# Two-layer transformer on one core: layer norms in groups of four tiles beside the attention loops, one block for feed-forward, second norm and values, rounded integer weights, an early store

## The chip, the cores and the metric

The kernel runs on one core of a Trainium2 chip. The metric is the device time of one execution in microseconds (us). In a profile TensorE is PE (its weight loads are PEld), VectorE is DVE, ScalarE is ACT, GpSimd is POOL and SyncE, which issues the DMAs, is SP.

## What is computed

Input `x` is 2 batches of 1024 tokens of 128 features, all float32. Four sublayers follow each other; each adds to `x` what it makes of the layer norm of `x`:

```python
x = x + L0_attn(layernorm(x))   # 16 key heads, 32 query heads of 64, ALiBi bias, causal softmax
x = x + L0_ffn(layernorm(x))    # h = silu(x Wg) * (x Wu); h Wd; weights are int32 / 127, hidden 384
x = x + L1_attn(layernorm(x))   # 16 heads of 64, causal, bias bo
x = x + L1_ffn(layernorm(x))    # 8 experts, top 2; an expert chosen more than 320 times is dropped whole
```

With 2048 tokens and two choices each, the 8 experts are chosen 512 times in the mean, so that for the inputs drawn here every expert is over its 320 places and the last sublayer adds nothing. The kernel finds that out at run time.

## The kernel before

The 2048 tokens are 16 tiles of 128 (`NT`), held in SBUF as `core.x` all the time. The program is a row of blocks. A block gives each engine its own list of instructions; engines meet by semaphores inside it and by a barrier between blocks. No list is made by a planner: each is written out by hand, and an engine works its list strictly in that order, waits included. The blocks:

1. `attention_layer`, first block: layer norm (`Norm`), its transposed result split into a rounded part `xh` and the rest `xl` (both fp32r), and the values of all heads, `V = norm(x) Wv`, as three fp32r products (L750 to L752) per half tile into the two score banks `core.S`; ACT moves one half out (L726), DVE the other (L713). In the second layer DVE at last adds `bo` to all of `x` (L716).
2. `attention_layer`, second block, the loop (`Attention.tensor`, `scalar`, `vector`, `gpsimd`): steps `s` over query tiles, 256 in layer 0 and 128 in layer 1, and ten steps more (`LAG + 7`) to drain. Each step makes the scores of a pair of heads (L452), takes their maxima on DVE (L592), the exponentials on ACT (L536), divides on POOL by the row sums (L398) and, three steps late, turns the probabilities on PE (L469), which ACT and DVE move out of PSUM (L545, L603). `values` (L484) multiplies them by `V`, four tiles of queries (a "q") at a time, and `out` (L497) by the output weights; `add` (L621) adds the result to four tiles of `x`. The sums of the last four q, on tiles 0 to 3, 4 to 7, 8 to 11 and 12 to 15, come at steps n-6, n, n+2 and n+8, so three groups of four tiles of `x` are complete before the last values are multiplied.
3. `feed_forward`: the layer norm again, then the int32 weights are made float32 and scaled by 1/127 on POOL (L815), turned on PE (L822), moved by ACT (L860). Gate and up products are plain float32 (L846, L848), in 12 units of 512 tokens by 128 hidden features over two pairs of banks; ACT makes silu (L867), DVE the product (L886), and after each three units come 12 down products (L834) and an addition to `x` (L876).
4. and 5. The two blocks of `attention_layer` for layer 1.
6. `mixture`: layer norm in float32 (`exact=True`), logits of 8 experts (L949), a chain of small DVE operations that picks the top two and counts them, up to `any_kept` (L1015). 7. `experts`: every engine loads `any_kept` and skips the block. 8. `store` (L1133): one DMA of `x` to the output, then SP waits for it.

`Norm` before: DVE sums four tiles (L119) and makes the negative means (L123), ACT takes `Square` with accumulation tile by tile (L175), DVE makes the variances (L129), ACT the root (L169), DVE one step of Newton's method on its reciprocal (L137 to L141) and the normed tiles (L145), PE turns four at a time (L197), ACT rounds (L187), DVE takes the rest (L153). Roots and scales come in halves of eight tiles:

```python
var(0)
for half in range(2):
    scale(half)            # L137-L141, then 8 tiles by L145
    if not self.exact:
        rest(2 * half)
        rest(2 * half + 1)
```

## Time and profile before

| | us |
|---|---|
| median of 3 runs | 1569.62 (1569.52 to 1570.94) |
| the profiled execution | 1569.77 |
| its span, first to last instruction | 1568.0 |
| PE busy | 1457.2 (93%) |
| DVE busy | 1145.4 (73%) |
| ACT busy | 1089.5 (69%) |
| POOL busy | 613.6 (39%) |

Granted TensorE clock: 0.974 of full speed in the mean. The DMA queues moved 10.99 MB.

Two kinds of view are used. A row by windows gives for a stretch of the span its length, the busy time of each engine (with its number of instructions), the granted clock, the share of the DMA engines and GB/s. A row of the timeline gives the start in us, the duration, engine, line, operation, output <- input, the number merged into the row and, in brackets, how long the engine idled before it and for whom. A float32 product shows as two matmul instructions (x2), an fp32r product as one.

### The profile page before, as it was taken

The page shows a single profiled execution, that of the slowest core. Times are in us where ns is not written, and L with a number is a line of the kernel's source. Part 1 is how long each engine was busy: PE and PEld are TensorE (multiplying, and loading weights), DVE is VectorE, ACT ScalarE, POOL GpSimd, SP SyncE. Part 2 cuts the span into 40 slices and gives each one's busy share as a digit, 9 for nine tenths or more (in the row PEclk, how much of TensorE's full clock was granted, in tenths as well). Part 3 has the DMA queues.
Part 4 walks back from the last instruction along what each step waited for, and adds up shares of the span by engine and source line. Part 5 has one row for each costly group of instructions (what it writes and reads, how often), then busy time and mean ns, then how long its engine had stood idle before and what let it go on. Part 6 is the DMA issues. An engine that isn't in the chain of part 4 may idle for free. (4 is left out here: it accounts for less than half of the span.)

```text
span 1568.0 us, 39035 instructions
## 1 busy us (share of the span) xinstructions
PE 1457.2 (93%) x14462; PEld 982.6 (63%) x14462; DVE 1145.4 (73%) x3007; ACT 1089.5 (69%) x2610; POOL 613.6 (39%) x868
## 2 busy tenths in 40 slices
PE   5899999999999999999999997868999999999993
PEld 4666666666666666666666664555666666666652
DVE  4677777777777777777777775357777777777764
ACT  4777777777777777777777775246777777777753
POOL 2244444444444444444444442013444444444430
PEclk9999999999999999999999998979999999999995
DMA  1000000000000000000000000000000000000000
GB/s 50 5 2 7 6 2 7 7 1 7 7 1 7 7 5 3 6 7 2 7 7 1 4 2 16 1 23 5 1 7 7 2 6 7 2 7 3 1 2 28
DMA packets 19440, 10.99 MB, mean 7 GB/s; under 512 B 7849, under 2 KB 18994, under 8 KB 19250
## 3 DMA queue, kind: packets, MB, share of 16 engines
q1 hardware_dynamic: 19250, 8.47, 2.0%
q8 instruction: 118, 1.93, 0.5%
q14 instruction: 72, 0.59, 0.1%
HBM read 7.41 MB, written 1.05 MB: 5 GB/s over the span
## 5 line engine op out<-in xcount | busy, mean ns | idle before, releaser
L398 POOL TENSOR_SCALAR a_prob<-a_prob,a_recip 128x128 f32<-128x128 f32 (+7 forms) x768 | 564.3, 747 | 834.1 <-DVE a_recip L612 834.1
L536 ACT ACTIVATE a_prob<-a_prob,a_neg_max 128x128 f32<-128x128 f32 (+7 forms) x768 | 592.6, 772 | 144.9 <-DVE a_neg_max L592 138.9
L592 DVE CUSTOM_DVE_ANT_0 a_prob<-scores,a_rel 128x128 f32<-128x128 f32 (+7 forms) x768 | 549.9, 754 | 117.6 <-PE scores L452 112.2
L484 PE MATMUL O<-a_PT,a_V 128*64 128x512 f32 (+3 forms) x2304 | 433.7, 498 | 0.0
L469 PEld LDWEIGHTS TP<-ident,a_prob 64*128 64x128 f32 x4616 | 278.5, 138 | 175.0 <-issue 120.8
L469 PE MATMUL TP<-ident,a_prob 64*128 64x64 f32 x4616 | 367.7, 231 | 19.7 <-ACT a_PT L545 16.7
L452 PE MATMUL scores<-a_Kh,a_Qh 64*128 64x512 f32 (+3 forms) x1152 | 287.2, 393 | 3.9 <-DVE a_Ql L580 2.8
L545 ACT ACTIVATE a_PT<-TP 128x512 f32<-128x512 f32 (+3 forms) x385 | 187.4, 487 | 102.0 <-PE TP L469 57.2
L452 PE MATMUL scores<-a_Kl,a_Qh 64*128 64x512 f32 (+3 forms) x1152 | 257.3, 345 | 0.0
L603 DVE COPY a_PT<-TP 128x512 f32<-128x512 f32 (+3 forms) x384 | 212.7, 554 | 58.5 <-PE TP L469 56.9
L452 PE MATMUL scores<-a_Kh,a_Ql 64*128 64x512 f32 (+3 forms) x1152 | 252.4, 344 | 0.0
L469 PE MATMUL PJ<-ident,a_prob 64*128 64x64 f32 x2296 | 237.3, 231 | 11.0 <-ACT a_PT L545 8.0
L484 PEld LDWEIGHTS O<-a_PT,a_V 128*64 128x64 f32 x2304 | 140.2, 136 | 161.6 <-issue 114.5
L469 PEld LDWEIGHTS PJ<-ident,a_prob 64*128 64x128 f32 x2296 | 179.9, 138 | 88.1 <-issue 58.3
L452 PEld LDWEIGHTS scores<-a_Kh,a_Qh 64*128 64x128 f32 x1152 | 157.3, 189 | 16.0 <-DVE a_Ql L580 4.0
L452 PEld LDWEIGHTS scores<-a_Kh,a_Ql 64*128 64x128 f32 x1152 | 160.0, 185 | 10.5
L452 PEld LDWEIGHTS scores<-a_Kl,a_Qh 64*128 64x128 f32 x1152 | 160.3, 186 | 5.1
L536 ACT ACTIVATION_READ_ACCUMULATOR a_prob<-a_prob,a_neg_max 128x1 f32 x768 | 146.5, 191 | 0.0
L603 DVE COPY a_PT<-PJ 128x384 f32<-128x384 f32 (+2 forms) x192 | 106.5, 555 | 29.9 <-PE PJ L469 29.1
L545 ACT ACTIVATE a_PT<-PJ 128x512 f32<-128x512 f32 (+3 forms) x191 | 92.6, 485 | 48.0 <-PE TP L469 34.2
L580 DVE TENSOR_TENSOR a_Kl<-scores,a_Kh 128x512 fp32r<-128x512 f32 x96 | 66.4, 692 | 66.6 <-ACT a_Kh L527 66.6
L527 ACT ACTIVATE a_Kh<-scores 128x512 fp32r<-128x512 f32 x96 | 57.3, 597 | 58.7 <-PE scores L427 58.6
(137 smaller groups left out, 1375.1 us busy)
## 6 DMA issues: line engine op xcount, KB each, us to landing
x<-L_attn_inputs SPq DMA_DIRECT2D x4, 256.0 KB, 4.0
a_raw<-L_attn_W_qkv SPq DMA_DIRECT2D x16, 64.0 KB, 2.1
a_raw<-L_attn_W_qkv SPq DMA_DIRECT2D x32, 32.0 KB, 1.9
a_w_o<-L_attn_W_out SPq DMA_DIRECT2D x16, 64.0 KB, 1.8
out<-x SPq DMA_DIRECT2D x1, 1024.0 KB, 5.9
a_wv<-L_attn_W_qkv SPq DMA_DIRECT2D x1, 512.0 KB, 6.0
a_wv<-L_attn_Wv SPq DMA_DIRECT2D x1, 512.0 KB, 3.6
a_raw<-L_attn_Wq SPq DMA_DIRECT2D x8, 64.0 KB, 2.1
```

Source lines behind the costliest of these rows:

```text
L398: nc.gpsimd.tensor_scalar(p, p, self.recip[:, h, e % 4:e % 4 + 1], 0.0, ALU.mult, ALU.add)\
L452: mm = nc.tensor.matmul(core.S[h][:, k0:k1], q[rows, :], k[rows, 0:k1 - k0], start=(part == 0), stop=(part == 2))
L469: mm = nc.tensor.transpose(self.bank(rs[half])[:, col:col + D], self.prob[h][e % 4][rows, k * P:(k + 1) * P], core.ident[rows, rows])
L484: mm = nc.tensor.matmul(core.O[h * D:(h + 1) * D, lo:512], self.V[:, b * QT + k, j * D:(j + 1) * D], self.PT[g][:, h, k, lo:512], start=(k ...
L527: nc.scalar.activation(self.split_of(u, m)[0][:], core.S[m % 2][:, 512:1024], ACT.Copy)\
L536: nc.scalar.activation(p[:, 0:nk], p[:, 0:nk], ACT.Exp, bias=self.neg_max[:, h, e % 4:e % 4 + 1], scale=-1.0, accum_out=self.row_sum[:, h, ...
L545: nc.scalar.activation(self.PT[t // 4][:, :, 4 * c:4 * c + nk, q0:q0 + D], self.bank(r)[:, 0:2 * nk * D].rearrange("p (h k q) -> p h k q", ...
L580: nc.vector.tensor_tensor(lo[:], core.S[m % 2][:, 512:1024], hi[:].bitcast(F32), ALU.subtract)\
L592: nc.vector.tensor_tensor_reduce(out=self.prob[h][s % 4][:, 0:nk], in0=core.S[h][:, 0:nk], in1=self.rel[:, SEQ - nk:SEQ], scale=-slope / 8 ...
L603: nc.vector.tensor_copy(self.PT[t // 4][:, :, 4 * c:4 * c + nk, q0:q0 + D], self.bank(r)[:, 0:2 * nk * D].rearrange("p (h k q) -> p h k q" ...
```

## The change

`Norm` has one instance for the whole program. Its 16 groups are numbered G = 0 to 15, four for each of the four norms, and every engine's part is a method for one group (`stats`, `variance`, `scale`, `rest` on DVE; `square`, `root`, `round` on ACT; `turn` on PE). Roots and scales come for four tiles instead of eight, and the normed tiles are made by POOL (`apply`) instead of DVE.

- Groups 4 to 6 and 12 to 14 (tiles 0 to 11 of the second and fourth norm) are spread over the last steps of the two loops.
- `middle` takes the place of three blocks: feed-forward, second layer's norm and its values. Group 7 and groups 8 to 11 of its norm stand between the products; `bo` is added by POOL, per group.
- Feed-forward weights are loaded, converted without scaling and turned during steps 3 to 5 of the first loop. Gate and up weights are kept as rounded fp32r integers and multiplied by `xh` and `xl` (two fp32r products in place of one float32 product); 1/127 is applied in silu, in the product and in the addition. Down products alternate over two banks.
- `begin` orders the first norm and values by groups, and loads the value weights ahead of tiles 8 to 15.
- `mixture` has only group 15 left to norm; the store of `x` is issued at its start. `store` is gone; `experts` waits for the early store, and stores again only if an expert is kept.

```diff
+    def apply(self, pool, G):
+        s = self.cols(G)
+        pool.wait_ge(self.scaled, G + 1)
+        wait(pool, self.turned, G - 1)
+        for n, t in enumerate(range(s.start, s.stop)):
+            tile = self.core.nc.gpsimd.tensor_scalar(self.xn[G % 2][:, n, :], self.core.x[:, t, :],
...
+        tile.then_inc(self.xn_ready, 1)
...
@@ Attention.gpsimd
+        if self.ffn is not None:
+            self.ffn.cast(pool)
...
+        for g in range(3):
+            self.norm.apply(pool, self.group + g)
...
@@ Attention.tensor, end of each step
+            if self.ffn is not None and 3 <= s <= 5:
+                self.ffn.turn(pe, s - 3)
+            if n + 4 <= s <= n + 6:
+                self.norm.turn(pe, self.group + s - n - 4)
...
+    def norm_scalar(self, act, late):
+
+        norm, G = self.norm, self.group
+        if late in (1, 2):
+            norm.square(act, G + late - 1)
+        if late == 2:
+            norm.root(act, G)
+        if late == 3:
+            norm.root(act, G + 1)
+            norm.square(act, G + 2)
+        if late == 4:
+            norm.root(act, G + 2)
+        if 4 <= late <= 6:
+            norm.round(act, G + late - 4)
...
+    def norm_vector(self, dve, late):
+        norm, G = self.norm, self.group
+        if 0 <= late <= 2:
+            wait(dve, self.dve_moved, self.emptied[self.fill["out", self.n // 4 - 4 + late]][1])
+            norm.stats(dve, G + late)
+        if late in (1, 2):
+            norm.variance(dve, G + late - 1)
+        if late in (2, 3):
+            norm.scale(dve, G + late - 2)
+        if late == 3:
+            norm.variance(dve, G + 2)
+        if late == 4:
+            norm.scale(dve, G + 2)
+        if 4 <= late <= 6 and G // 4 < 3:
+            norm.rest(dve, G + late - 4)
...
@@ middle, tensor
+            def hide(c):
+                pe.wait_ge(norm.split, 4 + c + 1)
...
+                    for k, ready in enumerate((gated, upped)):
+                        out = core.S[u % 2][:, 512 * k:512 * k + 512]
+                        nc.tensor.matmul(out, ffn.w_T[k][:, f, :], xh, start=True, stop=False)
+                        nc.tensor.matmul(out, ffn.w_T[k][:, f, :], xl, start=False, stop=True).then_inc(ready, 1)
...
+            hide(0)
+            hide(1)
+            down(0)
+            hide(2)
+            down(1)
+            down(2)
+            norm.turn(pe, 7)
+            hide(3)
+            norm.turn(pe, 8)
             down(3)
+            pe.wait_ge(hidden, 4 * NF)
+            for t in range(NT):
+                val.product(pe, t)
+                if t in (1, 5, 9):
+                    norm.turn(pe, 9 + t // 4)
...
@@ mixture, sync
                 sp.dma_start(gw[:], gate_w).then_inc(loaded, 16)
+                sp.dma_start(out_rows, core.x[:]).then_inc(stored, 16)
...
@@ experts, sync
+            sp.wait_ge(stored, 16)
             kept = sp.value_load(any_kept[0:1, 0:1], min_val=0, max_val=1)
             with sp.If(kept > 0):
...
+                sp.wait_ge(added, E * CH)
+                sp.dma_start(out_rows, core.x[:]).then_inc(stored, 16)
+                sp.wait_ge(stored, 32)
...
-def store(core, out):
...
-            sp.dma_start(out.rearrange("(n p) c -> p n c", p=P), core.x[:]).then_inc(stored, 16)
-            sp.wait_ge(stored, 16)
```

PE's list at the end of the first loop (`a_PT` are turned probabilities, `att_V` the values, `att_w_o` output weights). Before, from the products of the last q on:

```order
L484 MATMUL O<-a_PT,a_V 64x512 [waits a0_o_copied,a0_dve_moved,a0_act_moved]
L484 MATMUL O<-a_PT,a_V 64x512 x9
L484 MATMUL O<-a_PT,a_V 64x384 x2
L484 MATMUL O<-a_PT,a_V 64x256 x2
L484 MATMUL O<-a_PT,a_V 64x128 x2
L497 MATMUL TP<-a_w_o,a_o_sb 128x128 [waits a0_act_moved,a0_o_copied]
L497 MATMUL TP<-a_w_o,a_o_sb 128x128 x3
```

and now:

```order
L485 MATMUL O<-a_PT,att_V 64x512 [waits a0_o_copied,a0_dve_moved,a0_act_moved]
L485 MATMUL O<-a_PT,att_V 64x512 x5
L178 MATMUL scores<-ident,norm_xn 128x128 [waits norm_split,norm_xn_ready]
L178 MATMUL scores<-ident,norm_xn 128x128 x3
L485 MATMUL O<-a_PT,att_V 64x512 x4
L178 MATMUL scores<-ident,norm_xn 128x128 [waits norm_split,norm_xn_ready]
L178 MATMUL scores<-ident,norm_xn 128x128 x3
L485 MATMUL O<-a_PT,att_V 64x384 x2
L485 MATMUL O<-a_PT,att_V 64x256 x2
L485 MATMUL O<-a_PT,att_V 64x128 x2
L178 MATMUL scores<-ident,norm_xn 128x128 [waits norm_split,norm_xn_ready]
L178 MATMUL scores<-ident,norm_xn 128x128 x3
```

The turning of groups 4, 5 and 6 (L178) has moved in between the products of the last q, and each turning waits for POOL's normed tiles (`norm_xn_ready`) with the rest of the products queued behind it.

ACT's list at the same place, after the last exponential. Before:

```order
L545 ACTIVATE a_PT<-TP 128x2x4x64 [waits a0_filled]
L545 ACTIVATE a_PT<-PJ 128x2x3x64 [waits a0_filled]
L570 ACTIVATE a_o_sb<-O 128x512 [waits a0_filled,a0_valued]
L545 ACTIVATE a_PT<-TP 128x2x4x64 [waits a0_filled] x2
L570 ACTIVATE a_o_sb<-O 128x512 [waits a0_filled,a0_valued]
```

and now:

```order
L550 ACTIVATE a_PT<-PJ 128x2x3x64 [waits a0_filled]
L575 ACTIVATE a_o_sb<-O 128x512 [waits a0_filled,a0_valued]
L155 ACTIVATE norm_square_of,norm_squares<-x,norm_neg_mean 128x128 [waits norm_mean_ready]
L155 ACTIVATE norm_square_of,norm_squares<-x,norm_neg_mean 128x128 x3
L550 ACTIVATE a_PT<-TP 128x2x4x64 [waits a0_filled] x2
L155 ACTIVATE norm_square_of,norm_squares<-x,norm_neg_mean 128x128 [waits norm_mean_ready]
L155 ACTIVATE norm_square_of,norm_squares<-x,norm_neg_mean 128x128 x3
L162 ACT_TABLE_LOAD
L162 ACTIVATE norm_std<-norm_var 128x4 [waits norm_var_ready] x2
```

Four squares of group 4 now stand ahead of the last two moves of probabilities (L550), and the squares of group 5 and a table load ahead of the first root.

PE's list in the mixture (`gate_gwT` are the turned gate weights, `att_V` here the turned norm). Before it had four turnings (L197) and four groups of logits (L949); now:

```order
L1169 MATMUL PJ<-ident,gate_gw 128x8 [waits gate_loaded]
L1164 MATMUL PJ<-gate_gwT,att_V 128x8 [waits norm_rounded,gate_gw_copied]
L1164 MATMUL PJ<-gate_gwT,att_V 128x8 x3
L1164 MATMUL PJ<-gate_gwT,att_V 128x8 [waits norm_rounded]
L1164 MATMUL PJ<-gate_gwT,att_V 128x8 x3
L1164 MATMUL PJ<-gate_gwT,att_V 128x8 [waits norm_rounded]
L1164 MATMUL PJ<-gate_gwT,att_V 128x8 x3
L178 MATMUL TP<-ident,norm_xn 128x128 [waits norm_rounded,norm_xn_ready]
L178 MATMUL TP<-ident,norm_xn 128x128 x3
L1164 MATMUL PJ<-gate_gwT,att_V 128x8 [waits norm_rounded]
L1164 MATMUL PJ<-gate_gwT,att_V 128x8 x3
```

Three groups of logits stand ahead of the one turning that is left.

## Rows read from the trace of the kernel before

**Rows 1.** By windows, one per stage: length, PE, PEld, DVE, ACT, POOL, clock, DMA.

```profile
0.00:48.80 48.80, 29.59 (x112) 23.01 (x112) 24.29 (x56) 21.02 (x56) 9.36 (x19) 0.97 0.14 41
48.80:967.60 918.80, 895.73 (x9344) 599.40 (x9344) 705.65 (x1856) 677.31 (x1601) 398.44 (x568) 1.00 0.02 5
967.60:1018.10 50.50, 39.51 (x169) 24.89 (x169) 20.07 (x52) 19.94 (x55) 3.46 (x4) 0.83 0.04 13
1018.10:1063.40 45.30, 28.59 (x114) 22.27 (x114) 27.52 (x57) 19.58 (x55) 7.53 (x8) 0.81 0.07 21
1063.40:1530.50 467.10, 452.63 (x4672) 302.55 (x4672) 352.80 (x928) 339.61 (x801) 194.54 (x268) 0.99 0.02 4
1530.50:1559.50 29.00, 11.19 (x51) 10.50 (x51) 15.09 (x59) 12.01 (x42) 0.30 (x2) 0.52 0.00 1
```

**Rows 2.** Timeline, first block: first product, last product, and the loop's first.

```profile
18.14 0.76 PE L750 MATMUL scores<-a_wvh,a_xh 128*128 128x512 f32 x1
...
47.42 0.39 PE L752 MATMUL scores<-a_wvh,a_xl 128*128 128x512 f32 x1
...
48.86 0.47 PE L425 MATMUL scores<-a_xh,a_w_hi 128*128 128x512 f32 x1 [1.05 <-PEq L651]
```

**Rows 3.** By windows: PE's pace after two idle times of 2.26 us.

```profile
26.40:29.50 3.10, 3.00 (x7) 2.45 (x8) 0.62 (x2) 0.07 (x1) 0.00 (x0) 0.50 0.00 0
...
1040.40:1044.00 3.60, 3.56 (x15) 2.93 (x16) 1.66 (x3) 1.07 (x2) 0.00 (x0) 1.00 0.00 0
```

**Rows 4.** Timeline, POOL: first divisions, integer weights, a subtraction.

```profile
56.17 0.72 POOL L398 TENSOR_SCALAR a_prob<-a_prob,a_recip 128x128 f32<-128x128 f32 x2 [40.03 <-DVE a_recip L612]
...
1073.21 0.72 POOL L398 TENSOR_SCALAR a_prob<-a_prob,a_recip 128x128 f32<-128x128 f32 x2 [45.65 <-DVE a_recip L612]
...
972.89 3.45 POOL L815 TENSOR_SCALAR ffn_w_f<-ffn_w_int 128x384 f32<-128x384 int32 x3 [16.62 <-DMA ffn_w_int<-L_ffn_w_down]
...
1022.90 2.34 POOL L704 TENSOR_TENSOR a_wvl<-a_wv,a_wvh 128x1024 fp32r<-128x1024 f32 x1
```

**Rows 5.** Timeline, end of the first loop.

```profile
959.20 5.81 PE L484 MATMUL O<-a_PT,a_V 128*64 128x512 f32 x32
...
965.05 0.60 ACT L570 ACTIVATE a_o_sb<-O 128x512 f32<-128x512 f32 x1 [6.29 <-PE O L484]
...
966.90 0.69 DVE L621 TENSOR_TENSOR x<-TP,x 128x512 f32<-128x512 f32 x1 [6.90 <-PE TP L497]
```

**Rows 6.** Timeline of feed-forward and of `bo`.

```profile
984.34 1.28 ACT L867 ACT_TABLE_LOAD   x1
...
985.63 0.60 ACT L867 ACTIVATE ffn_silu<-scores 128x512 f32<-128x512 f32 x1
...
986.21 1.02 PE L846 MATMUL scores<-ffn_norm_xT,ffn_w_T 128*128 128x512 f32 x2
...
994.79 2.84 PE L834 MATMUL O<-ffn_w_T,ffn_h 128*128 128x128 f32 x24
...
1060.93 2.28 DVE L716 TENSOR_TENSOR x<-x,PJ 128x2048 f32<-128x2048 f32 x1
```

**Rows 7.** Views of two lines, squares and variances: duration ns min/median/max, then starts.

```profile
L175 ACT ACTIVATE a_norm_xn<-x,a_norm_neg_mean x32: 385/386/402, 5.5 to 1027.6; 128x128 f32<-128x128 f32 x32
...
L129 DVE TENSOR_SCALAR a_norm_var<-a_norm_squares x4: 171/172/1754, 8.8 to 1028.2; 128x8 f32<-128x8 f32 x4
```

**Rows 8.** Timeline, mixture and end.

```profile
1530.83 1.28 DVE L119 TENSOR_REDUCE moe_norm_sum<-x 128x4 f32<-128x512 f32 x2 [0.32 <-PEq L756]
...
1548.29 3.42 PE L949 MATMUL PJ<-gate_gwT,moe_norm_xT 128*128 128x8 f32 x16
...
1551.74 0.29 DVE L989 TENSOR_REDUCE gate_most<-PJ 128x16 f32<-128x128 f32 x1 [6.33 <-PE PJ L949]
...
1559.30 0.15 DVE L1015 TENSOR_REDUCE moe_any_kept<-gate_keep 1x1 int32<-1x8 f32 x1
...
1561.73 0.40 SPq L1133 DMA_DIRECT2D out<-x  x1
```

More of the change, by code:

```diff
@@ L480, in values @@
                 wait(pe, self.o_copied, q)
+                if q == 0 and self.ffn is not None:
+                    wait(pe, self.ffn.copied, 3)
             lo = max(0, k - 4 * g) * P
@@ L782, in feed_forward @@
[L782 to L802 removed]
+        val = Values(core, ctx, att, w_v)
@@ L838, in _, with loop @@
-            for c in range(4):
-                pe.wait_ge(norm.rounded, c + 1)
+            pe.wait_ge(const_ready, 1)
+            norm.turn(pe, 0)
+            for t in range(NT):
+                val.product(pe, t)
+                if t in (1, 5, 9):
+                    norm.turn(pe, 1 + t // 4)
+def loop(core, att):
+    nc = core.nc
+    with ExitStack() as ctx:
+        att.loop_memory(ctx)
+        if att.ffn is not None:
+            att.ffn.borrow(att.PT[1])
+        block = ctx.enter_context(nc.Block())
+        @block.sync
+        def _(sp):
+            if att.ffn is not None:
+                att.ffn.load(sp)
+            att.sync(sp)
+        @block.gpsimd
+        def _(pool):
+            att.gpsimd(pool)
+        @block.scalar
+        def _(act):
+            att.scalar(act)
+        @block.vector
+        def _(dve):
+            att.vector(dve)
+        @block.tensor
+        def _(pe):
+            att.tensor(pe)
@@ L862, in _, with gate @@
-            norm.round(act)
-            for u in range(4 * NF):
-                act.wait_ge(gated, u + 1)
-                if u >= 2:
-                    act.wait_ge(hidden, u - 1)
-                nc.scalar.activation(silu[u % 2][:], core.S[u % 2][:, 0:512], ACT.Silu).then_inc(silued, 1)
+            def gate(c):
+                for u in range(c * NF, (c + 1) * NF):
+                    act.wait_ge(gated, u + 1)
+                    if u >= 2:
+                        act.wait_ge(hidden, u - 1)
+                    nc.scalar.activation(silu[u % 2][:], core.S[u % 2][:, 0:512], ACT.Silu, scale=SCALE)\
+                        .then_inc(silued, 1)
@@ L972, in _ @@
             def _(dve):
-                norm.vector(dve)
+                norm.stats(dve, 15)
+                norm.variance(dve, 15)
+                norm.scale(dve, 15)
                 n = [0]
```

757 lines of the change are left out of this document (433 added, 324 removed).

## The prediction

> **What bounds the kernel now.** I read first the busy times by windows, one per stage. In the two loops, 918.8 and 467.1 us, PE is busy 97% of the time at a granted clock of 0.99 to 1.00 [rows 1]. The change adds little to their steps, so what can be won lies in the other 182 us: first block 48.8, feed-forward 50.5, second norm and values 45.3, mixture 29.0 and the 8.5 behind it. There PE is busy 61, 78, 63 and 39%, and the clock is 0.97, 0.83, 0.81 and 0.52 [rows 1]: each begins with a norm during which PE waits. Then I read the timeline at each edge, for what PE waits for, and at the loops' ends, where the moved work has to find room.
>
> **First block.** The first product starts at 18.14, the last at 47.42, the loop 1.4 us later [rows 2]. Before, twelve squares of 0.385 us [rows 7] stand ahead of the first root, now four: 8 x 0.385 = 3.1 us less. One turning instead of two stands ahead of the first product, some 1.5 us, and four normed tiles instead of eight; POOL's four, at 0.36 each (as the 128x128 divisions [rows 4]), take 1.5, about what DVE's first four take. First product near 13.2, 5 us earlier. The 29.3 us from first to last product hold an idle time of 2.26 us and 3.1 us at half clock behind it [rows 3], which cost 2.3 + 1.5; I keep 1.4 of a wait for group 3, whose squares stand behind seven value moves on ACT. Net **-7.4** (from -9, all waits gone, to -4, clock late).
>
> **Start of the first loop.** The weights took 5.0 us from first issue (967.88, the end of the stage before) to POOL's start at 972.89 [rows 4]. POOL then converts three times 384 columns: not in the trace without scaling, so at least 0.5 each (the 0.36 of 128 float columns [rows 4] and a little more) and at most L815's 1.15 (3.45 for three). It is free 6.5 to 8.5 us after the loop's start; the first division stood 7.3 after it (48.86 to 56.17 [rows 2, 4]). Nine turnings and three moves are new in steps 3 to 5. I take **+0.8**, between 0 and 2.
>
> **Ends of the loops.** Before: products of the last q 959.20 to 965.0, copy, `out`, addition ended at 967.59 [rows 5]. Now, in this order:
> - DVE sums group 0 of the coming norm ahead of the last reciprocal: 0.69 + 0.16 us; ACT's four squares (1.65) stand ahead of the last moves, and DVE's variance waits for them with its own moves behind it. The last products start 1.3 us late, at 960.5.
> - Three of eight k (one k is 0.89 us: 5.81 is 6.5 full ones) are done at 963.2; then PE wants group 0. Its chain: the second four squares, ahead of the root on ACT, end near 961.7; table load 1.28 and root 0.2; five scale operations 1.0; POOL's four tiles 1.5 and hand-overs: 965.85. PE stands 2.65 us.
> - Three turnings cost 0.5 each, less 0.4 that runs beside the copy: 1.1.
> - An idle time of 2.26 us was followed by half clock once and by full clock once [rows 3]; half clock for 3.1 us would cost 1.5, I take half: 0.8.
>
> Sum +5.9 each time, **+11.8** for the two (a hidden chain would leave +1.3 to +2.5 each, a slow one +9).
>
> **The middle**, from the first instruction of feed-forward (967.9) to the second loop (1063.5), 95.6 us. A float32 product of 512 columns takes two passes of 0.43 us (986.21 and the two behind it fill 0.86); an fp32r product starts every 0.2325 us (47.42 is one of a row of such). So 24 float32 products, 20.6 us, become 48 at 0.2325 = 11.2. The unit's chain is then longer than PE's 0.93: two products to the gate 0.66, silu 0.60, product 0.69 (as the addition, of the same form) [rows 5, 6], with hand-overs 2.05 per two units, 1.03 each. Laid out from the block's start:
> - units 0 to 5 with a table load at the start and four squares between, down(0) of 2.84 [rows 6]: to 10.8;
> - units 6 to 8, down(1), down(2): 19.5; turning of group 7: 20.0. Its root and a table load lie beside down(1) and down(2);
> - units 9 to 11 wait for the rest of group 7 (21.45) and then for ACT, which has four squares and a table load of 1.28 ahead of them: last product ready at 27.0; down(3) 29.9;
> - 16 value products of 1.4 and three turnings of 0.5: 23.9, and 1.6 of waits for DVE's moves (below): 55.4. Edge 1.1, 56.5; clock 0.8 as above: 57.3.
>
> The addition of `bo`, 2.28 us of DVE at the end [rows 6], goes to POOL and off the path. 95.6 to 57.3: **-38.3** (-43 if no wait of ACT shows, -33 if the clock is at half through units 9 to 11 and down(3)).
>
> Two rules of the Trainium skill bear on this. First the row: DVE's variance takes 0.17 us and once 1.75, beside POOL's subtraction of 1022.90 to 1025.24, with which it ends [rows 7, 4]. So a small DVE operation may wait out a POOL instruction, and the change puts `apply`, `bo` (1.2 each) and the split beside DVE's scale operations; the 1.6 above hold 0.8 for it. "SBUF — State Buffer", section "SBUF: two separate sides", says that the pair of ports that DVE and GpSimd share is a lock held for a whole instruction, the loser fully blocked; by this rule the trace agrees. Second: the silu load takes 1.28 us and the next silu starts 0.01 behind it [rows 6]; the new lists hold eleven loads against nine on the way taken. "ScalarE: Activation LUTs", section "What ACT_TABLE_LOAD costs", states some 2.66 us per switch with a drain. By that, two loads more would cost an estimated 2.8 us over mine, 1522 in all; the sum goes by the row.
>
> **Start of the second loop.** It ran at a part of the clock: first division 9.75 us after the block's start (1063.46), against 7.3 in the first loop [rows 4]. Values now run up to it without `bo`: **-2.4** (or 0).
>
> **Mixture.** From 1530.83 to the logits' end at 1551.74 it is 20.9 us [rows 8]. Now only group 15: sums and means 0.95, squares 1.65, variance, root and scales 1.6, POOL 1.5. That is 5.7. Beside it, from 3.3 on, PE makes 12 tiles of logits at 0.43 (3.42 for 8 tiles [rows 8], half clock): 8.4. Turning 1.1, rounding 0.6, four tiles 1.7: 11.9. **-9.0** (-13 at full clock, -7.5 with late waits). The DVE chain to `any_kept`, 7.7 us, stays.
>
> **Store.** Before, SP issues it at 1561.73, 2.3 us behind `any_kept` [rows 8]; the span ends at 1568.0. Now the end of `experts` ends the span: **-6.2** (-5.5 if its own end costs something).
>
> Sum: -7.4 + 0.8 + 11.8 - 38.3 - 2.4 - 9.0 - 6.2 = -50.7. From the profiled execution's 1569.77 that is 1519.1; the median of the runs is 0.15 lower: **1519.0 us**.
>
> **Rivals.**
> - *The norms hide better.* If the group's chain comes before PE wants it, both ends cost 2 instead of 5.9, -8: 1511. For it: ACT is nearly idle for 6.3 us before 965.05 [rows 5]. Against it: the second squares and the load stand ahead of the first root. 10%.
> - *Small waits pile up.* By the port rule named above, five DVE operations per group with SBUF operands meet POOL's 0.36 to 1.2: in six late groups 1.5 us each, 9 in all, where I have 0.8: 1527. Half clock after each stall adds 3. 12%.
> - *Slower.* The loops' steps get a new rhythm: POOL starts late in step 0 and the ring of three banks falls in another phase. There are 384 steps of 3.6 us; from 0.132 us more per step on (50.7/384) the gain is gone, and at 0.2 the time would be 1519 + 77 = 1596. Against it: PE is busy 97% with the same list. 1%.
> - *The store isn't early*: if an expert were kept, it would be issued a second time at the end, with all experts' work. Against it: the span of before ends without them [rows 8]. Or it still ends the span: 1525. 1%.
>
> **Numbers.** My forecast's own case has 76% (1513 to 1525). To hold 8 in 10 over all cases, and since the terms' bounds add up to some 8 us when taken as independent, the range is 1510 to 1529. About 0.2% (3.1 us) can be told from no change here. Faster by more 0.98, same 0.01, slower 0.01.
>
> **What would show it.** In the new profile: first product at 13 to 14 us; the loops' middle parts unchanged per step; a PE idle time of 2 to 3 us before the first turning at each loop's end, ended by POOL; middle block of 55 to 60 us; a second idle time there behind a table load; DVE operations of 0.17 us stretched beside POOL; logits done 11 to 13 us after the mixture's start; the DMA of `x` beside the last norm and an end 2 to 2.5 us behind `any_kept`. Wrong it would be if the loops differ by more than 3 us away from their ends, or if the middle takes over 63 us.

## The result, and the profile after

| | before | after |
|---|---|---|
| median of the runs, us | 1570.28 (1569.52 to 1572.19, 4 runs) | 1517.83 (1517.43 to 1518.3, 4 runs) |
| ratio, 95% interval | | 0.9664 (0.9648 to 0.9681) |
| the profiled execution / its span, us | 1569.77 / 1568.0 | 1518.3 / 1516.5 |

Forecast were 1519.0 and a range of 1510 to 1529. One execution of an experiment below (squares between the moves) took 3220.29 us and is left out of every comparison. The busy times by windows of the changed kernel, one row per stage (begin, first loop, middle, second loop, mixture to the logits' end, the rest), in the columns of [rows 1]:

```profile
0.00:42.80 42.80, 27.78 (x112) 21.24 (x112) 21.43 (x52) 20.94 (x58) 16.65 (x37) 1.00 0.17 46
42.80:967.80 925.00, 901.14 (x9365) 600.37 (x9365) 713.38 (x1883) 686.77 (x1635) 406.60 (x583) 1.00 0.02 5
967.80:1023.80 56.00, 48.35 (x260) 39.18 (x260) 33.59 (x77) 32.48 (x82) 21.77 (x34) 1.00 0.07 18
1023.80:1494.40 470.60, 454.21 (x4684) 302.46 (x4684) 358.57 (x952) 347.76 (x832) 200.38 (x280) 1.00 0.02 4
1494.40:1506.50 12.10, 8.33 (x37) 7.74 (x37) 1.87 (x9) 3.80 (x12) 2.04 (x6) 0.60 0.31 88
1506.50:1516.50 10.00, 0.57 (x2) 0.50 (x2) 6.06 (x22) 0.31 (x1) 0.00 (x0) 0.50 0.00 0
```

Against [rows 1]: the 95.8 us of two stages are one of 56.0, in which PE is busy 86% instead of 71% and at full clock instead of 0.83 and 0.81. The loops are 6.2 and 3.4 us longer. Set against each other by the first instruction of each block, the terms are:

| term, us | forecast | measured |
|---|---|---|
| first block (start of the loop 48.83 to 42.83) | -7.4 | -6.0 |
| start of the first loop (to its first addition, 33.01 to 33.30) | +0.8 | +0.3 |
| ends of the loops | +5.9 and +5.9 | +5.4 and +5.7 |
| middle (95.6 to 55.75) | -38.3 | -39.8 |
| start of the second loop (first division 9.75 to 7.34) | -2.4 | -2.4 |
| mixture, to the logits' end (20.9 to 12.0) | -9.0 | -9.0 |
| store | -6.2 | -6.2 |
| the loops' steps, not in the forecast | 0 | +0.5 and +0.1 |
| sum | -50.7 | -51.4 |

The last line but one is no larger than the differences between executions of the changed loop. Its additions to `x` drift against those of before by an even 0.5 us from the first to the 62nd, and in the experiments below, where the same steps run, by 0.2 to 0.8.

The first block differs between executions too. In the eleven profiles that have it unchanged, the loop starts at 41.93 to 42.96 us, so the -6.0 of this one execution stands for -5.9 to -6.9. The last section says where the difference lies.

The timeline of the changed kernel's first block, first product, an operation beside POOL, and PE's two idle times:

```profile
13.39 0.80 PE L775 MATMUL scores<-a_wvh,norm_xh 128*128 128x512 f32 x1 [1.41 <-DVE norm_xl L149]
13.46 1.12 DVE L131 TENSOR_TENSOR norm_tmp<-norm_rstd 128x4 f32<-128x4 f32 x1
23.85 0.47 PE L775 MATMUL scores<-a_wvh,norm_xh 128*128 128x512 f32 x1 [0.44 <-DVE att_V L787]
32.95 0.66 PE L178 MATMUL TP<-ident,norm_xn 128*128 128x128 f32 x4 [1.29 <-POOL norm_xn L141]
```

The end of the first loop, from the last `out` but two on. Before, the two `out` ahead of [rows 5]:

```profile
952.00 1.16 PE L497 MATMUL PJ<-a_w_o,a_o_sb 128*128 128x128 f32 x8
...
958.11 1.16 PE L497 MATMUL PJ<-a_w_o,a_o_sb 128*128 128x128 f32 x8
```

and now:

```profile
946.80 1.16 PE L498 MATMUL PJ<-att_w_o,a_o_sb 128*128 128x128 f32 x8
...
954.02 2.08 PE L498 MATMUL PJ<-att_w_o,a_o_sb 128*128 128x128 f32 x8
956.02 3.46 PE L485 MATMUL O<-a_PT,att_V 128*64 128x512 f32 x12
956.22 1.28 ACT L162 ACT_TABLE_LOAD   x1
958.83 5.20 POOL L141 TENSOR_SCALAR norm_xn<-x,norm_neg_mean,norm_rstd 128x128 f32<-128x128 f32 x12 [6.96 <-DVE norm_rstd L134]
960.62 0.66 PE L178 MATMUL scores<-ident,norm_xn 128*128 128x128 f32 x4 [1.14 <-POOL norm_xn L141]
...
967.07 0.69 DVE L644 TENSOR_TENSOR x<-TP,x 128x512 f32<-128x512 f32 x1
```

And by windows ahead of and during the second `out` of these:

```profile
951.00:954.00 3.00, 1.44 (x32) 1.11 (x30) 1.63 (x4) 2.33 (x10) 0.87 (x1) 1.00 0.00 0
954.00:957.00 3.00, 3.00 (x15) 2.15 (x14) 1.53 (x3) 2.91 (x10) 0.00 (x0) 0.50 0.00 0
```

From the `out` at 946.80 to the last addition it now takes 20.27 us; before, from 952.00 to 966.90, 14.90. The 5.4 of difference are, row by row: `out` 1.1 late (7.22 behind the one before it, 6.11 before), its eight products 2.08 instead of 1.16 and the three k of the last products 3.46 instead of 2.67 (three times 0.89), together 1.7 at a granted clock of 0.50; PE's idle time of 1.14; the rest, 1.4, the three turnings. PE had been busy 48% of the 3 us before the clock fell.

The 1.7 at half clock are part of this sum, but they are not what the half clock costs. In another execution of the same instructions (the run with the late store, second loop) the clock stayed at full, and PE then waits longer for the same POOL tiles:

```profile
1480.96 1.16 PE L498 MATMUL TP<-att_w_o,a_o_sb 128*128 128x128 f32 x8
1482.05 2.80 PE L485 MATMUL O<-a_PT,att_V 128*64 128x512 f32 x12
1487.56 0.65 PE L178 MATMUL scores<-ident,norm_xn 128*128 128x128 f32 x4 [2.72 <-POOL norm_xn L141]
```

From the start of `out` to the first turning it is 6.60 us at either clock (954.02 to 960.62, and 1480.96 to 1487.56). What sets this length is the chain of ACT, DVE and POOL to the first group's tiles. Over all profiles with this loop end unchanged, from the last `out` but two to the last addition, it takes 20.25 to 20.64 us; the clock, falling earlier or later or not at all, is worth at most 0.4 of them.

The middle block:

```profile
968.05 1.28 ACT L1028 ACT_TABLE_LOAD   x1 [1.66 <-PEq L902]
976.04 2.84 PE L1000 MATMUL O<-ffn_w_T,mid_h 128*128 128x128 f32 x24
...
989.67 0.50 PE L991 MATMUL scores<-norm_xh,ffn_w_T 128*128 128x512 f32 x1 [1.41 <-DVE norm_xl L149]
990.49 1.28 ACT L1028 ACT_TABLE_LOAD   x1
991.78 1.08 ACT L1028 ACTIVATE mid_silu<-scores 128x512 f32<-128x512 f32 x2
993.25 0.47 PE L991 MATMUL scores<-norm_xh,ffn_w_T 128*128 128x512 f32 x1 [1.47 <-DVE mid_h L1068]
995.36 2.94 PE L1000 MATMUL PJ<-ffn_w_T,mid_h 128*128 128x128 f32 x24 [0.50 <-DVE mid_h L1068]
```

Laid against the forecast's milestones, from 968.05 on: down(0) ends at 10.8 (forecast 10.8), down(2) at 19.8 (19.5), units 9 to 11 start at 21.6 (21.45), down(3) ends at 30.2 (29.9), the block at 55.75 (57.3). The last column of waits names what the forecast named: DVE's split behind the turning, and then silu behind squares and a table load. That load takes 1.28 us and the next silu starts 0.01 behind it, as in [rows 6]. No half clock falls into the block.

Mixture and end (before: [rows 8]):

```profile
1494.88 0.41 SPq L1150 DMA_DIRECT2D out<-x  x1
1504.58 1.87 PE L1164 MATMUL PJ<-gate_gwT,att_V 128*128 128x8 f32 x8 [0.69 <-ACT att_V L168]
1506.49 0.29 DVE L1209 TENSOR_REDUCE gate_most<-PJ 128x16 f32<-128x128 f32 x1 [7.95 <-PE PJ L1164]
1514.03 0.15 DVE L1235 TENSOR_REDUCE moe_any_kept<-gate_keep 1x1 int32<-1x8 f32 x1
```

The logits are done 12.0 us after the stage's first instruction (1494.48); the span ends 2.3 behind `any_kept`.

### The profile page after: what moved, and what is told of

It reads as the page before. It is cut to its first block and busy times, and to the rows that moved or that the text cites. A ratio compares the mean times of both kernels' runs of the same rounds, so it can differ in the third digit from the quotient of the medians.

```text
span 1516.5 us, 39090 instructions
## 1 busy us (share of the span) xinstructions
PE 1440.4 (95%) x14460; PEld 971.5 (64%) x14460; DVE 1134.9 (75%) x2994; ACT 1092.1 (72%) x2620; POOL 647.4 (43%) x940
## 5 line engine op out<-in xcount | busy, mean ns | idle before, releaser
L615 DVE CUSTOM_DVE_ANT_0 a_prob<-scores,att_rel 128x128 f32<-128x128 f32 (+7 forms) x768 | 549.9, 753 | 117.8 <-PE scores L451 112.0
L485 PE MATMUL O<-a_PT,att_V 128*64 128x512 f32 (+3 forms) x2304 | 435.5, 499 | 0.0
L550 ACT ACTIVATE a_PT<-TP 128x512 f32<-128x512 f32 (+3 forms) x385 | 187.7, 487 | 102.5 <-PE TP L468 50.6
L468 PE MATMUL PJ<-ident,a_prob 64*128 64x64 f32 x2296 | 237.6, 231 | 11.5 <-ACT a_PT L550 8.3
L485 PEld LDWEIGHTS O<-a_PT,att_V 128*64 128x64 f32 x2304 | 140.1, 136 | 160.5 <-issue 113.8
L550 ACT ACTIVATE a_PT<-PJ 128x512 f32<-128x512 f32 (+3 forms) x191 | 92.7, 485 | 47.8 <-PE TP L468 43.3
```

Of the source, the lines that this page charges most:

```text
L468: mm = nc.tensor.transpose(self.bank(rs[half])[:, col:col + D], self.prob[h][e % 4][rows, k * P:(k + 1) * P], core.ident[rows, rows])
L485: mm = nc.tensor.matmul(core.O[h * D:(h + 1) * D, lo:512], self.V[:, b * QT + k, j * D:(j + 1) * D], self.PT[g][:, h, k, lo:512], start=(k ...
L550: nc.scalar.activation(self.PT[t // 4][:, :, 4 * c:4 * c + nk, q0:q0 + D], self.bank(r)[:, 0:2 * nk * D].rearrange("p (h k q) -> p h k q", ...
L615: nc.vector.tensor_tensor_reduce(out=self.prob[h][s % 4][:, 0:nk], in0=core.S[h][:, 0:nk], in1=self.rel[:, SEQ - nk:SEQ], scale=-slope / 8 ...
```

## The experiments

All are edits of the changed kernel, and "the changed kernel" below is its profiled execution. Stage lengths are from first instruction to first instruction, as in the table above: 42.83, 925.2, 55.75, 470.7 and 22.0.

**Is the store's gain whole?** The store goes back behind the experts.

```diff
 mixture, SP:
-                sp.dma_start(out_rows, core.x[:]).then_inc(stored, 16)
 behind experts(...), in a block of its own:
+                sp.dma_start(out_rows, core.x[:]).then_inc(stored, 16)
+                sp.wait_ge(stored, 16)
```

> Only the store of x is moved back to the very end, behind the experts. Theory (the issue, the 1 MB transfer and its wait stood alone on the path, 6.2 us of the changed kernel's gain): time +6.2 against the changed kernel, 1524.0; every stage before any_kept to within 0.3 us of the changed kernel's. Rival (the early 1 MB transfer beside the last norm slows that norm or the logits, so that part of the gain is given back there): time +5.0 to +5.7, and the stretch from the mixture's first instruction to the logits' end shorter than the changed kernel's 11.97 us by 0.5 to 1.2.

Median 1525.38 (1525.17 to 1526.0); span 1523.3, last stage 28.3 instead of 22.0: +6.3. From the stage's first instruction to `any_kept` it is 19.56 us here and 19.55 in the changed kernel, so the early transfer of 1 MB (5.1 us to landing) slows nothing that shows. The rival is out.

**What costs at the loops' ends?** First, ACT's order: the root of the first group ahead of the squares of the second, and on DVE its scale operations ahead of the third group's sums.

```diff
 norm_scalar:
-        if late in (1, 2):
-            norm.square(act, G + late - 1)
+        if late == 1:
+            norm.square(act, G)
         if late == 2:
             norm.root(act, G)
+            norm.square(act, G + 1)
 norm_vector:
+            if late == 2:
+                norm.scale(dve, G)
+                norm.variance(dve, G + 1)
             norm.stats(dve, G + late)
...                       (and these two no longer behind the sums)
```

> At both loops' ends ACT takes the first group's root ahead of the second group's squares, and DVE scales the first group ahead of the third group's sums. Theory A (the first turning waits for a chain of squares, table load, root, scale, POOL, in that order): POOL's first tile starts some 1.0 us earlier (958.83 to 957.8 in the first loop), PE's idle time of 1.14 and 1.52 us before the first turning falls to 0 to 0.5, the time falls by 1.5 to 2.5 us, to about 1516. Theory B (what costs at the loops' ends is mostly ahead of the last products: their late start and the half clock from 954 to 957.8, and PE's idle time only takes up slack that returns at the second or third turning): the time falls by less than 0.8 us, and an idle time of 0.5 us or more stands before a later turning.

Median 1516.33 (1514.77 to 1517.36); span 1513.9. The loops are 1.0 and 1.4 us shorter, 2.4 in all (the medians differ by 1.5). Of these, 0.7 and 1.2 lie between the last `out` but two and the last addition (19.53 and 19.34 us instead of 20.27 and 20.57). PE's idle time before the first turning fell from 1.14 to 0.44 (timeline of this run, first loop; in the second loop 0.18 instead of 1.52):

```profile
953.64 2.07 PE L498 MATMUL PJ<-att_w_o,a_o_sb 128*128 128x128 f32 x8
...
959.36 0.66 PE L178 MATMUL scores<-ident,norm_xn 128*128 128x128 f32 x4 [0.44 <-POOL norm_xn L141]
```

Theory A: a shorter chain to the first group is a gain. The half clock stayed.

Second, PE's order: the first turning two k later.

```diff
-            if n + 4 <= s <= n + 6:
-                self.norm.turn(pe, self.group + s - n - 4)
+            for g in {n + 5: (0, 1), n + 6: (2,)}.get(s, ()):
+                self.norm.turn(pe, self.group + g)
```

> PE turns the first group of the coming norm only after five of the eight k of the last products instead of three, with the second group right behind it; nothing else moves. Theory A (the idle time before the first turning is pure loss): both loops end 0.7 to 1.3 us earlier, 1.5 to 2.5 us in all, about 1516. Theory B (the second turning then waits for POOL's second group, and rounding and splitting come later): no gain, within 0.5 us, with the same idle time before the second turning. The half clock at the last outs stays under both, since nothing ahead of it changes: 2.08 us for the eight products of L498 in the first loop.

Median 1518.62 (1517.68 to 1519.12); the loops 1.2 and 0.1 us longer in the profile. The runs overlap with those of the changed kernel (1517.43 to 1518.3), so the time does not tell them apart. The two ends went different ways. First loop:

```profile
953.78 1.16 PE L498 MATMUL PJ<-att_w_o,a_o_sb 128*128 128x128 f32 x8
954.87 4.51 PE L485 MATMUL O<-a_PT,att_V 128*64 128x512 f32 x20
960.38 0.66 PE L178 MATMUL scores<-ident,norm_xn 128*128 128x128 f32 x4 [1.01 <-POOL norm_xn L141]
962.13 0.66 PE L178 MATMUL scores<-ident,norm_xn 128*128 128x128 f32 x4 [1.09 <-POOL norm_xn L141]
962.72 2.76 PE L485 MATMUL O<-a_PT,att_V 128*64 128x384 f32 x12
```

In this execution the clock did not fall ahead of `out` (1.16 us), though nothing ahead of it had been changed. PE was early, found POOL's first group no sooner than before, waited twice, and ran the twelve products behind that at half clock: 2.76 us instead of the 1.51 that they take at full. This end took 21.17 us, 0.9 more. In the second loop the clock fell ahead of `out` and was full again for the last products; PE waited once:

```profile
1490.36 0.66 PE L178 MATMUL scores<-ident,norm_xn 128*128 128x128 f32 x4 [0.72 <-POOL norm_xn L141]
```

This end took 19.66 us, 0.9 less than the changed kernel's 20.57: theory A, once. The gain does not show in the loop's length, since in this execution the clock also fell 13.4 us after the second loop's start, and its first addition came 33.93 us after it instead of 33.03. What moving the reader is worth stays open; what the profile prices here is where the clock falls.

Third, on top of the first, ACT's four squares between the last two moves instead of ahead of both.

```diff
             if 0 in turns:
                 move(s - LAG, 0)
+            if s == n + 2:
+                self.norm.square(act, self.group)
 norm_scalar:
-        if late == 1:
-            norm.square(act, G)
 vector, behind move(s - LAG, 1), and no longer in norm_vector:
+            if s == n + 2:
+                self.norm.variance(dve, self.group)
```

> On top of the run that takes the first root ahead of the second squares: ACT squares the first group between its last two moves of probabilities, not ahead of them, and DVE's variance stands behind its last move. Theory A (the last out and the last products are late because four squares stand ahead of the moves, 1.1 us): the last two moves of the first half start 1.0 to 1.2 us earlier, out too; PE then waits again for POOL's first group, 1.0 to 1.5 us against 0.44, since that chain gets only some 1.1 us earlier. Against the run it builds on: each loop's end 0.8 to 1.2 us shorter, and, where the clock falls ahead of the last out in that run (2.07 us for its eight products) and no longer does, up to 1.5 us more. Sum -1.6 to -5, about 1512 in the time. Theory B (PE's order is bound by POOL's first group alone): turning not earlier than 959.36 - 0.3, no gain, within 0.5 us.

Median of three runs 1515.71 (1514.51 to 1515.83; the fourth is the one left out). The loops are 924.2 and 469.2 us, as in the run it builds on (924.2 and 469.3): theory B. `out` stands 0.4 us earlier within the loop, still at half clock (2.07), the turning gains 0.35, and the third turning then waits 0.32 for POOL.

Fourth, the whole: the three groups away from the first loop's end, to the start of the middle.

```diff
 first loop: no apply, turn, norm_scalar and norm_vector at its end
 middle, PE:
+            norm.turn(pe, 4)
+            norm.turn(pe, 5)
             hide(0)
+            norm.turn(pe, 6)
             hide(1)
 (and on ACT, DVE and POOL the same steps in the order of the first block)
```

> The three norm groups that stood beside the first loop's end are computed at the start of the middle block, the first unit right behind the first two; the second loop is untouched. Theory: the first loop gets shorter by 5.4 (what its end lost), and the half clock at its last outs goes: 1.16 us for eight products again instead of 2.08. The middle gets longer by the first group's chain, sums 0.86, squares 1.6, a table load 1.28, root and scale 1.2, POOL 1.7, turning, rounding and splitting 2.2, = 8.9, by 1 to 2 of turnings and by waits of 1 to 4: +11 to +15. Net +5.5 to +9.5. Rival (the moved groups are worth little, since they cost at the loop's end what they save later): net -1 to +3.

Median 1527.07 (1526.72 to 1527.11). The first loop is 919.6 us, 5.6 shorter, `out` at 1.16 us; the middle is 70.8, 15.1 longer. PE in the first 9 us of it, by windows:

```profile
962.00:971.00 9.00, 1.12 (x4) 0.72 (x4) 3.59 (x14) 5.31 (x21) 1.73 (x4) 0.60 0.38 109
```

The first unit starts 13.0 us after the block's start instead of 0.04. The place beside the loop costs 5.6 and saves 15.1. A part of the 15.1 is clock: it was at half from 963.77 to 977.42.

**POOL or DVE for subtracting and scaling?** The tiles of all groups go to DVE.

```diff
-    def apply(self, pool, G):
-            tile = self.core.nc.gpsimd.tensor_scalar(self.xn[G % 2][:, n, :], ...
 at the end of scale(dve, G):
+            tile = self.core.nc.vector.tensor_scalar(self.xn[G % 2][:, n, :], ...
```

> The tiles of every norm group are subtracted and scaled by DVE, right behind the scale operations, not by POOL. In the kernel before such a tile took 0.49 us on DVE beside POOL's work (8 in 3.4 us, 494 ns each), against POOL's 0.435 now. Theory A (POOL's 1.74 per group is on the path and the ports are shared): if a tile takes DVE 0.2 us when POOL is quiet, each exposed group comes 0.9 us earlier: first product -0.9, each loop's end -1, mixture -0.9, middle within 1: 2 to 4 us less. Theory B (a tile takes DVE as long as POOL, and DVE's moves queue behind it): the turnings come no earlier and DVE's moves and splits come 1 to 2 us later per group in the middle and at the loops' ends: 2 to 8 us more. Either way the small DVE operations of 0.24 to 0.66 us beside POOL go back to 0.17.

Median 1523.37 (1522.61 to 1525.39): 5.5 us slower. Stages 44.6, 925.5, 59.7, 469.8, 21.3. Both theories were right, in different places. A group takes DVE 1.11 us with POOL quiet (1.74 on POOL). In the second loop's end, where PE waits for that chain alone, 0.9 us are won (some 0.3 of them the clock, which did not fall ahead of `out` there as it did in the changed kernel). In the first loop's end the first turning came 0.7 earlier, but the third then waited 0.64 for DVE's split, and nothing was won. The mixture's 0.7 is no gain of the edit: POOL's tiles are ready there 2.4 us before PE turns them (5.9 and 8.3 us after the stage's first instruction), and what differed is that the clock fell 3.8 us after the stage's start instead of 2.2. In the first block the same four tiles take 2.21 beside POOL's subtraction, and three scale operations of 4 columns take 0.52, 1.12 and 0.51 beside its casts and subtractions (this run's timeline):

```profile
8.91 1.12 DVE L133 TENSOR_SCALAR norm_tmp<-norm_tmp 128x4 f32<-128x4 f32 x1
10.61 2.21 DVE L137 TENSOR_SCALAR norm_xn<-x,norm_neg_mean,norm_rstd 128x128 f32<-128x128 f32 x4
992.98 0.50 PE L976 MATMUL scores<-norm_xh,ffn_w_T 128*128 128x512 f32 x1 [2.69 <-DVE norm_xl L145]
```

In the middle DVE is the crowded engine: the split that units 9 to 11 wait for is queued behind group 8's tiles, 2.69 us of idle PE instead of 1.41, and PE waits for value moves (0.49, 0.90 and 1.44). There POOL's slower tile is the cheaper one.

**What are the fp32r products worth in place?** One float32 product on the rounded half instead of two fp32r ones; the rest `xl` is left out.

```diff
-                        nc.tensor.matmul(out, ffn.w_T[k][:, f, :], xh, start=True, stop=False)
-                        nc.tensor.matmul(out, ffn.w_T[k][:, f, :], xl, start=False, stop=True)
+                        nc.tensor.matmul(out, ffn.w_T[k][:, f, :], xh.bitcast(F32), start=True, stop=True)
```

> The gate and up products of feed-forward are float32 products of the rounded half alone, one instead of two fp32r products, as the kernel before computed them on exact operands (the low half of the normed x is left out of them). Theory (24 float32 products at 0.86 us against 48 at 0.2325: PE's work +9.4 us; a unit's pace goes from the chain's 1.03 to PE's 1.72 us): units 0 to 8 cost +6.2, units 9 to 11, which wait for ACT anyway, +1 to +2: the middle 62 to 64 us instead of 55.75, time +7 to +8. Rival (the units are bound by ACT and DVE or the norm's chain rules, so PE's products hide): middle +0 to +4.

Median 1522.95 (1522.65 to 1523.58); the middle 60.4, +4.65, while PE's work in it grew by 8.4 (48.35 to 56.78 busy). From the first product to down(0) the six units take 10.4 us, 1.73 each, against 7.95 now; units 6 to 8 5.2 against 3.7; units 9 to 11 5.3 against 4.6. My expectation took 1.03 for today's pace everywhere, but with the table load at the start and four squares among them it is 1.33 and 1.22. Half of what PE saves is given back to ACT's and DVE's chain.

**What is it worth that the weights are ready?** Loads, casts and turnings at the start of the middle.

```diff
 first loop: att.ffn = None
 middle, PE (POOL: ffn.cast first, ACT: ffn.copy, SP: ffn.load first):
+            for k in range(3):
+                ffn.turn(pe, k)
+            pe.wait_ge(ffn.copied, 3)
             hide(0)
```

> The integer weights of feed-forward are loaded, cast, turned and copied at the start of the middle block instead of in the first loop. Theory: the first unit starts some 5.0 (issue to POOL, as before) + 1.4 (three casts) + 0.9 (last turning and copy) = 7.3 us later, and PE, idle that long, runs at half clock for some 3 us behind it, +1.5 less what the units' chain hides; the first loop gets 0.8 shorter (three turnings in steps 3 to 5). Sum +6.5 to +8. Rival (the clock does not fall, or the squares of group 7 and the value weights' split use the time): +5 to +6.5. If the first loop does not change, the +0.8 that it lost ahead of its end had another cause than the turnings.

Median 1528.73 (1527.75 to 1530.64). The middle is 67.3, +11.5: the first unit starts 10.3 us after the block's start, not 7.3, because the three turnings share one bank and alternate with the copies, 1.54 us each at half clock, and the first units run at half clock too:

```profile
976.54 0.87 PE L723 MATMUL O<-ident,mid_w_f 128*128 128x128 f32 x3 [0.67 <-ACT ffn_w_T L729]
979.54 0.79 PE L995 MATMUL scores<-norm_xh,ffn_w_T 128*128 128x512 f32 x1 [0.58 <-ACT ffn_w_T L729]
```

And the first loop does not get shorter: to its first addition it takes 33.84 us, 0.5 more than with the turnings (33.30). By windows, steps 3 to 5 of this run:

```profile
51.00:54.00 3.00, 2.38 (x23) 1.36 (x21) 2.22 (x8) 2.65 (x8) 0.94 (x2) 1.00 0.01 3
54.00:57.00 3.00, 2.72 (x30) 2.02 (x27) 2.69 (x10) 2.04 (x6) 1.15 (x2) 0.90 0.00 0
57.00:60.00 3.00, 3.00 (x29) 2.92 (x28) 1.90 (x7) 1.76 (x6) 1.37 (x2) 0.53 0.02 5
```

The clock fell here; with the turnings PE is busy 2.86 and 3.00 of the first two of these windows, and the clock stayed at 1.00. The kernel before had the same gaps (busy 2.40 and 2.73) at a clock of 1.00. The fall here stands 13.6 us after the loop's start. One at 13.4 to 13.5 stood in the second loop of three other profiles (turnings later, float32 products, all edits together), and their first addition came at 33.85 to 33.93 us instead of 33.03 to 33.05. Without these 0.85 the 33.84 would be 33.0, as before the change (33.01): an estimate, by which the nine turnings stood in time that PE had, and cost 0.3.

**Units 9 to 11.** ACT takes their silu ahead of group 9's squares, DVE their multiplications ahead of its variance.

```diff
-            norm.square(act, 9)
             gate(3)
+            norm.square(act, 9)
```

> In the middle ACT takes the last three silu ahead of the four squares of group 9, and DVE the last three multiplications ahead of that group's variance. Theory (units 9 to 11 wait for ACT, whose squares, 1.55 us, and table load stand ahead of them): the last down products start 1.0 to 1.5 us earlier than 27.3 us after the block's start, and the middle gets 0.7 to 1.5 us shorter. Rival (group 9, now late, makes PE wait before its turning behind value product 1): the down products start earlier, but the turning of group 9 shows an idle time and the middle's length stays within 0.3 us.

Median 1516.62 (1516.5 to 1518.05). down(3) starts 26.0 us after the block's start instead of 27.3, the middle is 54.9, 0.8 shorter, and group 9 is still in time. The wait that the forecast saw was real, and a part of it could be ordered away.

**The start of the second loop.** `bo` on DVE again, behind the last value.

```diff
-            add_bo(0) ... add_bo(3)        (POOL)
+            nc.vector.tensor_tensor(core.x[:], core.x[:], bo_wide[:]..., ALU.add)
```

> The addition of bo goes back to DVE, behind the last value move (2.28 us in the kernel before), and POOL no longer does it. Theory (PE stands while DVE adds, and the second loop then starts at a part of the clock): the middle +2.3, the second loop's first division 2.0 to 2.4 us later after the block's start than 7.34, as before the change, and the time +4 to +5. Rival (the second loop's slow start came from something else in the old block): the middle +2.3, the first division within 0.3 us of 7.34, the time +2 to +2.6.

Median 1520.45 (1519.53 to 1525.21). The middle is 2.2 longer, and the first division stands 7.36 us after the loop's start: the rival. PE's first product behind the idle time, with a window over it, in this run and at the same place in the kernel before:

```profile
1025.57 0.47 PE L424 MATMUL scores<-norm_xh,att_w_hi 128*128 128x512 f32 x1 [3.23 <-PEq L934]
1024.00:1027.00 3.00, 1.43 (x6) 1.05 (x6) 1.26 (x1) 0.46 (x1) 0.00 (x0) 1.00 0.08 22
```

```profile
1063.51 0.47 PE L425 MATMUL scores<-a_xh,a_w_hi 128*128 128x512 f32 x1 [3.23 <-PEq L651]
1063.00:1066.00 3.00, 2.47 (x6) 1.47 (x6) 0.84 (x2) 0.60 (x1) 0.00 (x0) 0.67 0.17 44
```

PE stands 3.23 us in both; the clock then fell in one execution and not in the other. One of this run's four executions, without a profile, took 1525.21 at a mean clock of 0.987 (the others 0.990 and 0.991); whether the slow start was back in it is not shown.

**Together.** First root first, squares between the moves, silu first, and in the mixture PE turns group 15 ahead of the third group's logits.

```diff
-                for g in range(3):
-                    logits(g)
+                logits(0)
+                logits(1)
                 norm.turn(pe, 15)
+                logits(2)
                 logits(3).then_inc(logits_done, 1)
```

> The edits that theory supports, together: first root ahead of the second squares, first squares between the last moves, the last three silu ahead of group 9's squares, and in the mixture PE turns the last group ahead of the third group's logits, so that rounding it runs beside them. Expected against the changed kernel: loops' ends -2.4 (measured) and -1.6 to -5, middle -0.8 (measured), mixture -0.6 to -0.9 (PE has 0.69 us of idle time there and turns 1.1 earlier): 1508 to 1513 in the time. If the gains are not additive (each shifts the stall to the next group), it stays at 1514 or more.

Median 1514.02 (1513.09 to 1514.66, 5 runs), ratio to the kernel before 0.9640 (0.9627 to 0.9653), all five runs below all four of the changed kernel. Loops 1.0 and 0.7 shorter, middle 0.8, mixture 1.7: the logits end after 10.3 us instead of 12.0. In this execution the clock fell 13.5 us after the second loop's start, which cost that loop some 0.8 (its first addition came 33.85 us after its start instead of 33.03); without it the loops are those of the run with squares between the moves (924.2 and 469.2).

What the new order gave in the mixture can be read against the run with squares between the moves, which has the old order and in which the clock fell as late: 4.1 us after the stage's start, 4.3 here, 2.2 in the changed kernel. The operation behind the logits, in that run and in this one:

```profile
1502.76 0.29 DVE L1212 TENSOR_REDUCE gate_most<-PJ 128x16 f32<-128x128 f32 x1 [7.13 <-PE PJ L1167]
```

```profile
1502.21 0.29 DVE L1213 TENSOR_REDUCE gate_most<-PJ 128x16 f32<-128x128 f32 x1 [6.25 <-PE PJ L1167]
```

These are 11.2 and 10.3 us after the stage's start (1491.56 and 1491.88). So the old order with a late fall of the clock already wins 0.8 of the 1.7, and the order is worth the other 0.9.

## Why the prediction was right, and where its steps were not

The total is right by its terms, with some luck in how their errors fall: the first block gave 1.4 us less than forecast and the middle 1.5 more.

- **Middle.** The layout held to 0.3 us at the four milestones ahead of the values. What was too much are the reserves: the half clock (0.8) never came, and of the 1.6 for DVE's late moves 0.8 was used. The port rule of "SBUF — State Buffer", "SBUF: two separate sides" (the Trainium skill) agrees with the trace of the first block: a DVE operation of 0.16 us took 1.12 at 13.46 and ended with POOL's subtraction (13.29 to 14.57). In the middle little was stretched. The figure in "ScalarE: Activation LUTs", "What ACT_TABLE_LOAD costs" (the Trainium skill) would have given 1522, by the prediction's estimate. This trace does not agree with its drain: all eleven loads take 1.283 us, the five ahead of a root start 0.02 us behind the activation before them, and the root 0.01 behind the load. The rival "small waits pile up" (1527) is out by the time, 1517.8.
- **First block.** -6.0 instead of -7.4. The first product came where it was laid (13.39, forecast 13.2). Mis-sized was the stretch behind it: I left out that group 1's turning (0.6) now stands in it, took 1.4 for waits, which are 0.44 and 1.29, and did not ask how long the first products run at half pace, which was one product (0.2) longer here than before.
- **Start of the first loop.** The step was wrong: POOL had cast by 48.7 (0.47 each), before its first division was due, and that stood 7.3 after the start as before. What the stretch lost is 0.3, which the experiment puts down to the turnings.
- **Ends of the loops.** The sum was +11.1 against +11.8. The late start (forecast 1.3, measured 1.1) and the turnings (1.1 and 1.4) held, and so did the wait for POOL's first group: where the clock stayed at full, PE stood 2.72 us, forecast 2.65. The term that was wrong is the half clock's 0.8, added on top of that wait. When the clock falls ahead of `out`, PE's work takes up to 1.7 longer and the wait is shorter by as much (1.14 and 1.52 were left), since the group's tiles come when ACT, DVE and POOL have made them. The rival "norms hide better" did not come, as the group was never there before PE wanted it; with the root ahead of the second squares the ends became 0.7 and 1.2 shorter.
- **Start of the second loop.** -2.4 came, but the reason given does not carry it: with `bo` back in its place the slow start did not return in the profile. What is shown is that the clock fell there in the one profile of the kernel before and in none of the twelve of the changed kernel and its edits (first division 7.34 to 7.37 us after the loop's start); what decides it is open. In three of the twelve it fell 13.4 to 13.5 us after the start instead, and cost 0.8 to 0.9.
- **Mixture and store** came as laid, the store with its experiment. The mixture's -9.0 belongs to a clock that falls early in it; with a late fall it would have been -9.8 (the run with squares between the moves).

## What to carry to other kernels

Work moved beside a busy engine's loop is worth what the new place leaves of it: three norm groups cost 5.6 us there and saved 15.1, even with their chain in bad order. When an engine waits, price the chain that it waits for: root before the next squares shortened it and the two ends by 0.7 and 1.2 us, while 1.7 us more work in front of the same wait cost at most 0.4. Where the clock falls differs between executions of one program and moves a stage by 0.8, so a gain of that size in one profile is compared with a profile in which the clock fell at the same place. A faster product counts only down to the pace of the next engine: 8.4 us less work on PE was 4.65 in time.

## What the runs showed of the hardware

- The clock falls after sparse stretches of PE, and not every time. With the same instructions ahead of it, the last `out` but one of the first loop ran at half clock (2.07 to 2.08 us) in six executions and at full clock (1.16) in one; 3.23 us of idle PE ahead of the second loop were followed by a clock of 1.00 once and of 0.67 and less once.
- At the program's start the clock column says nothing. From 13.39 to 18.6 twelve fp32r products start 0.43 us apart, half pace, where the column has 1.00, and then 0.23. The trace's first clock record stands at 18.74, where the pace changes, and the column counts the time without a record as full. In the kernel before it was eleven products from 18.14 on, with the first record at 22.95, so that the 0.97 of its first row in [rows 1] is too high as well. In the eleven profiles with this first block the first record stands between 16.79 and 18.96, and the loop starts between 41.93 and 42.96: the longer the half pace, the later the loop, by some half of it. The pace of equal instructions is the surer witness.
- POOL's tile of 128x128 with two columns of operands takes 0.435 us (four in 1.74), 0.36 with one; casting int32 to float32, 128x384, 0.47, against 1.15 with a multiplication in the same instruction [rows 4].
